# Products of the second cross-attention's weights made in the first stage's tail, and the experts' rows added to x by accumulating gathers

## The chip, the cores and the metric

The kernel runs on one core of one Trainium2 chip. The metric is the device time in microseconds (us) of one execution. The engines are PE (TensorE, matrix products), DVE (VectorE), ACT (ScalarE), POOL (GpSimd) and SP (SyncE, which here only issues DMAs). A DMA issued from SP or ACT is read by one of their queues; an indirect DMA is issued from POOL.

## The reference

`x` is 32 batches of 32 tokens of 512 numbers, 1024 tokens in all, `ctx` is 32 batches of 257 rows of 512. Two layers are added to `x`, one after the other:

```python
x = x + L0_xattn(layernorm(x), ctx, bias, ...)      # 16 heads, normalised q and k
x = x + L0_attn(layernorm(x), ...)                  # linear attention with a running sum
x = x + L0_ffn(layernorm(x), ...)                   # 8 experts, top 2 of each token, and a shared expert
x = x + L1_xattn(layernorm(x), ctx, ctx, mask, ...) # one head of 512
x = x + L1_attn(layernorm(x), ...)                  # causal, one head of 64
x = x + L1_ffn(layernorm(x), ...)                   # fp4 quantised products
```

The change touches the experts' last step and `L1_xattn`. There

```python
Q = q @ Wq.T + bq;  K = ctx @ Wk.T + bk;  V = ctx @ Wv.T + bv
attn = softmax(where(mask == 0, -inf, Q @ K.T / sqrt(512)))
out = (attn @ V) @ Wo.T + bo
```

Since there is one head, `Wq` and `Wk` enter as one product of 512x512, and so do `Wv` and `Wo`; the biases enter as three small vectors and one row (`bv` through `Wo`).

## The kernel before, in words

The program is four blocks of hand-written engine programs, one behind the other, `phase_a` to `phase_d`. In each block every engine has its own list of instructions, ordered by hand, with semaphores between them, and a block ends for all engines when the last of them is done. Tokens are worked on in 8 tiles of 128 (`TILES`), 4 batches each. `X` [128, 8, 512] stays in SBUF over all blocks.

**Phase a** is `L0_xattn`, `L0_attn` and the experts' routing. It is a software pipeline over the tiles: `iteration(i, own, nxt, past)` runs 20 slots (`SLOTS`), and slot k holds the attention unit k of tile i (16 units: scores L339, transposed probabilities L348 to L350, values L360 to L362), steps of `chain(i, k)` for tile i-1 at the slots of the table `AT` ("wo" at 0, "xT2" 3, "qkv" 7, "am" 9, "num" 10, "z" 11, "xT3" 14, "log" 15, "cum" 18), and half projections of keys and values for the next tile (L60 to L62). Iteration 7 has no next tile, so its late slots have no projections. Iteration 8 has only the chain of tile 7: small products on PE, each waiting for DVE and followed by it. PE executes its list strictly in order. A product of the chain goes to one PSUM bank, `misc`, guarded by the semaphore `misc_free`.

**Phase b** is the feed-forward stage with its experts. Expert results go to DRAM (`expert_out`, `ys_dram`), 15 groups of rows. Behind the last store POOL issues 16 indirect DMAs (L1291), two for each tile, which fetch the rows of each token into buffers `gathered`, and DVE adds each buffer to `X` (L1446), two additions for each tile.

**Phase c** is `L1_xattn` and `L1_attn`, over 4 pairs of tiles (`PAIRS`). The list `STAGES` sets the order on every engine: for r = 0 and 1 "xT4" (transposed normalised x), "g" (times the product of Wq and Wk), "hide" (mask), "s" (scores), "p" (softmax), "pT", "o" (times context), "stat4" and "norm4" (statistics and normalised tile of the next pair), "oT", "z" (times the product of Wv and Wo, added to X). The self-attention stages of the pair before stand between. Two things precede this in the first pair. SP loads, in this order, Wq and Wk with their biases (`first_consts`, semaphore `w_first`), the context of both tiles of pair 0 (each 2056 KB of `ctxT`, four pieces of `keys`, a `mask`; `load(0, r)`), and the remaining constants (`consts`, `w_in`), among them Wv and Wo. And PE makes the products: `first_products` (16 matmuls L1591 of 512 columns, 32 of one column L1601, 4 of one column L1605) ahead of "xT4", and `second_products` (16 of L1591, 4 of L1615) ahead of "pT". DVE moves the results out of PSUM (L1790, L1886 to L1888, L1828). POOL computes only the inverse deviations (L1727, L1728). DVE at "hide" waits for the context of its tile (both tiles, before it takes the first scores), and at "p" of pair 0 for all of `consts`.

**Phase d** is the quantised feed-forward stage.

Of the kernel before, what the change touches and what calls it, by code (L numbers as in the profile page):

```python
# [6 lines left out]
F32 = mybir.dt.float32  # L7
F32R = mybir.dt.float32r
# [16 lines left out]
K = 2  # L25
# [55 lines left out]
TAIL_AT = 5  # L81
KT_LATE = 4
# [18 lines left out]
def phase_a(nc, A, X, XN3T, chosen, slot_of, xs_dram, xs_out):  # L101
    with ExitStack() as ctx:
        sb = lambda n, s, d=F32: ctx.enter_context(nc.sbuf_tensor("pa_" + n, s, d))
        sem = lambda n: ctx.enter_context(nc.semaphore(n))
        wk = [sb("wk_hi", [P, C, D], F32R), sb("wk_lo", [P, C, D], F32R)]
        wv = [sb("wv_hi", [P, C, D], F32R), sb("wv_lo", [P, C, D], F32R)]
        wq = sb("wq", [P, C, D])
# [3 lines left out]
        ctx_hi = [sb(f"ctx_hi{r}", [P, C, KH * P], F32R) for r in range(2)]  # L111
        ctx_lo = [sb(f"ctx_lo{r}", [P, C, KH * P], F32R) for r in range(2)]
# [75 lines left out]
        slot_base = sb("slot_base", [P, E])  # L188
        bank = [ctx.enter_context(nc.psum_tensor(f"pa{b}", [P, 512], F32)) for b in range(8)]
        k_ps, v_ps, kt_ps, s_ps, pt_ps, pv_ps, misc = bank[0], bank[1], bank[2], bank[3:5], bank[5], bank[6], bank[7]  # L190

# [28 lines left out]
        zeroed, xs_sent = sem("a_zeroed"), sem("a_xs_sent")  # L220
        xn3_stored = sem("a_xn3")
# [23 lines left out]
        def iterations(eng, body):  # L245
# [5 lines left out]
            with eng.Fori(2, TILES - 1) as i:  # L251
# [8 lines left out]
                  (upto, A["upto"]), (slot_base, A["slot_base"])]  # L260

        with nc.Block() as block:

            @block.sync
            def _(sp):
# [26 lines left out]
                with sp.Fori(0, TILES - 1) as i:  # L292
                    for j in range(BT):
                        load_ctx(i + 1, j)
                    sp.wait_ge(zeroed, 16 * i + 16)
                    zero_slots(i + 1)

            @block.tensor
            def _(pe):
# [128 lines left out]

                def iteration(i, own, nxt, past):
                    for k in range(SLOTS):  # L430
                        if own and k < UNITS:
                            scores(i, k)
# [16 lines left out]
                        if half:  # L449
                            projected(*half)  # L450

# [12 lines left out]
            def _(act):  # L464
# [44 lines left out]

                def iteration(i, own, nxt, past):  # L510
                    for k in range(SLOTS):
# [22 lines left out]
                        if past and k == AT["log"]:  # L534
                            act.wait_ge(lg_ready, i)
                            act.activation(lgexp[:], lg[:], ACT.Exp, bias=lgmax[:], accum_out=lgsum[:]).then_inc(lgexp_ready, 1)

# [81 lines left out]
            def _(dve):  # L619
# [223 lines left out]
                def iteration(i, own, nxt, past):  # L843
                    step.restart()
                    for k in range(SLOTS):
# [12 lines left out]
                        if not own and nxt and k == TAIL_AT:  # L858
                            dve.wait_ge(tail_t, 1)
                            dve.tensor_copy(ktailT[:].rearrange("p c b -> p (c b)"), kt_ps[:, 0:C * B]).then_inc(tail_done, 1)  # L860
                        half = half_of(i, k, KT_LATE - 1, own, nxt)
# [83 lines left out]
def phase_b(nc, A, X, XN3T, chosen, slot_of, xs_dram, ys_dram, xs_out, q_dram):  # L945
    with ExitStack() as ctx:
# [27 lines left out]
        row_of = sb("row_of", [P, K * TILES], I32)  # L974
# [13 lines left out]
        gathered = [raw[m][:, c, :] for m in range(3) for c in range(C)] + [xs[r][:, m, :] for r in range(2) for m in range(HALF)]  # L988
# [15 lines left out]
        g_in = [sem(f"g_in{t}") for t in range(TILES // 2)]  # L1004
# [12 lines left out]
        with nc.Block() as block:  # L1017
# [254 lines left out]
            def _(pool):  # L1272
# [16 lines left out]
                for t in range(TILES):  # L1289
                    for k in range(K):  # L1290
                        pool.indirect_dma_start(gathered[K * t + k], None, ys_dram,  # L1291
                                                bass.IndirectOffsetOnAxis(row_of[:, K * t + k:K * t + k + 1], 0)).then_inc(g_in[t // 2], 16)

            @block.vector
            def _(dve):
# [146 lines left out]
                for t in range(TILES):  # L1442
                    if t % 2 == 0:
                        dve.wait_ge(g_in[t // 2], 16 * K * 2)
                    for k in range(K):
                        step(dve.tensor_tensor(X[:, t, :], X[:, t, :], gathered[K * t + k], ALU.add))  # L1446
# [11 lines left out]
def phase_c(nc, A, X, XN3T, prefetch):  # L1458
    with ExitStack() as ctx:
# [6 lines left out]
        wq, wk = (XN3T[:, :, m * D:(m + 1) * D] for m in range(2))  # L1466
        wv, wo, wqk, wvo = (sb(n, [P, C, D]) for n in ("wv", "wo", "wqk", "wvo"))
        bq, bk, bv = (sb(n, [P, C]) for n in ("bq", "bk", "bv"))
        bq_wide, bv_wide = sb("bq_wide", [P, C, P]), sb("bv_wide", [P, C, P])
        g_b, k_b, row_b = sb("g_b", [P, C]), sb("k_b", [P, C]), sb("row_b", [P, 1])  # L1470
# [30 lines left out]
        wide = sem("wide")  # L1501
        w_full, w_ready = sem("w_full"), sem("w_ready")
        b_full, b_ready = sem("b_full"), sem("b_ready")
# [9 lines left out]
        first_consts = [(ident, "ident"), (wq, "l1_wq"), (bq, "l1_bq"), (wk, "l1_wk"), (bk, "l1_bk"),  # L1513
                        (bv, "l1_bv")]
        consts = [(own_batch, "own_batch"), (ctx_tail, "ctx_tail_rows"), (wv, "l1_wv"), (wo, "l1_wo"), (bo, "l1_bo"), (bo2, "s_bo"), (aq, "s_wq"), (ak, "s_wk"),
                  (av, "s_wv"), (ao, "s_wo"), (aqk_b, "s_bqk"), (av_b, "s_bv"), (causal, "causal")]

# [22 lines left out]
        with nc.Block() as block:  # L1540

            @block.sync
            def _(sp):
# [9 lines left out]
                for dst, name in first_consts:  # L1553
                    sp.dma_start(dst if name in ("l1_wq", "l1_wk") else dst[:], A[name]).then_inc(w_first, 16)
                load(0, 0)
                load(0, 1)
                for dst, name in consts:
# [821 lines left out]
```

## Time and profile before

| | us |
|---|---|
| three timed runs, median (lowest to highest) | 1811.95 (1811.32 to 1812.8) |
| the profiled execution, its own time | 1815.98 |
| the profiled execution, its span | 1814.2 |
| phase a, from the span's start to the first work of phase b | 784.8 |
| phase b, to the first load of phase c | 485.1 |
| phase c, first load to phase d's first statistics (1522.3) | 252.3 |

All times of rows are those of the profiled execution, from the span's start. The time that the execution itself took is 1.8 us above its span. A matmul of float32 operands appears as two records, so "x32" of such a line is 16 matmuls; the ends of PE's records are modelled and overlap their followers.

### The profile page before, as it was taken

What the parts mean: (1) busy time and instruction counts of PE and PEld (TensorE: products, weight loads), DVE (VectorE), ACT (ScalarE), POOL (GpSimd) and SP (SyncE); (2) the same over time, 40 slices, a digit from 0 to 9 for tenths busy, and PEclk for the clock granted to TensorE, in tenths of its full rate; (3) what the DMA queues carried; (4) which work ended last, traced back from release to release, by engine and by line L of the source; (5) the groups of instructions that cost most, each with busy time, mean ns of one, the idle gap of its engine ahead of it and who ended that gap; (6) DMA issues with size and microseconds to landing.
All of it is one profiled execution on the core that took longest, in us unless ns stands there. A gap on an engine that the chain in (4) does not pass through costs nothing. (4 is left out here: it accounts for less than half of the span.)

```text
span 1814.2 us, 25436 instructions
## 1 busy us (share of the span) xinstructions
PE 1586.8 (87%) x8562; PEld 1276.9 (70%) x8562; DVE 1167.5 (64%) x2607; ACT 594.2 (33%) x1276; POOL 568.8 (31%) x417
## 2 busy tenths in 40 slices
PE   6999999999999999657989999992799884788897
PEld 2877878787878787445768888882545552678886
DVE  2456575757575757568878999994244445478673
ACT  2444444444444444132124555550011111311111
POOL 2643444444444442112022231214000002533242
PEclk9999999999999999769899999997799996799998
DMA  6220111111111110052325878864834431300000
GB/s 219 81 82 24 70 36 70 35 69 35 69 35 69 35 58 12 12 185 93 121 82 181 301 279 309 281 243 122 319 125 181 171 133 50 108 6 6 12 6 18
DMA packets 74751, 197.06 MB, mean 109 GB/s; under 512 B 7088, under 2 KB 26544, under 8 KB 67248
## 3 DMA queue, kind: packets, MB, share of 16 engines
q1 hardware_dynamic: 62608, 170.35, 26.1%
q10 hardware_dynamic: 9504, 17.31, 2.9%
q0 software_dynamic: 2560, 8.39, 1.4%
q8 instruction: 45, 0.74, 0.2%
q14 instruction: 34, 0.28, 0.0%
HBM read 173.21 MB, written 39.58 MB: 117 GB/s over the span
## 5 line engine op out<-in xcount | busy, mean ns | idle before, releaser
L560 POOL TENSOR_TENSOR pa_kinv<-pa_kn,pa_mhalf 128x16 f32<-128x16 f32 x64 | 186.5, 2914 | 240.8 <-DVE pa_kn L631 240.5
L1285 POOL TENSOR_TENSOR pb_hid_lo<-pb_gated,pb_hid_hi 128x256 fp32r<-128x256 f32 x60 | 69.1, 1165 | 216.0 <-ACT pb_hid_hi L1249 215.5
L698 DVE CUSTOM_DVE_ANT_0 pa_logit<-pa,pa_bias 128x257 f32<-128x257 f32 x128 | 54.1, 423 | 126.5 <-issue 125.7
L1315 DVE TENSOR_TENSOR pb_w_lo<-pb_raw,pb_w_hi 128x2048 fp32r<-128x2048 f32 x51 | 124.0, 2435 | 8.3 <-ACT pb_w_hi L1195 8.3
L60 PE MATMUL pb<-pb_xn_hi,pb_w_lo 128*128 128x256 f32 (+1 forms) x368 | 120.3, 327 | 9.7 <-DVE pb_w_lo L1315 9.7
L60 PE MATMUL pd<-pd_wgu_hi,pd_xT_lo 128*128 128x352 f32 x256 | 91.8, 359 | 35.8 <-DVE pd_xT_lo L2211 13.6
L500 ACT ACTIVATE pa_prob<-pa_logit,pa_nmax 128x257 f32<-128x257 f32 x128 | 65.4, 511 | 169.7 <-DVE pa_nmax L698 169.6
L62 PE MATMUL pb<-pb_xn_hi,pb_w_hi 128*128 128x256 f32 (+1 forms) x368 | 119.1, 324 | 0.0
L61 PE MATMUL pb<-pb_xn_lo,pb_w_hi 128*128 128x256 f32 (+1 forms) x368 | 119.0, 323 | 0.0
L1195 ACT ACTIVATE pb_w_hi<-pb_raw 128x2048 fp32r<-128x2048 f32 x51 | 97.5, 1915 | 57.9 <-PE pb L62 42.9
L60 PE MATMUL pa<-pa_wk_hi,pa_ctx_lo 128*128 128x512 f32 x256 | 108.3, 423 | 0.0
L60 PE MATMUL pa<-pa_wv_hi,pa_ctx_lo 128*128 128x512 f32 x256 | 106.9, 418 | 0.0
L62 PE MATMUL pa<-pa_wv_hi,pa_ctx_hi 128*128 128x512 f32 x256 | 101.1, 395 | 0.0
L61 PE MATMUL pa<-pa_wv_lo,pa_ctx_hi 128*128 128x512 f32 x256 | 100.8, 394 | 0.0
L62 PE MATMUL pa<-pa_wk_hi,pa_ctx_hi 128*128 128x512 f32 x256 | 100.7, 394 | 0.0
L61 PE MATMUL pa<-pa_wk_lo,pa_ctx_hi 128*128 128x512 f32 x256 | 99.9, 390 | 0.0
L61 PE MATMUL pd<-pd_wgu_lo,pd_xT_hi 128*128 128x352 f32 x256 | 89.8, 351 | 0.0
L62 PE MATMUL pd<-pd_wgu_hi,pd_xT_hi 128*128 128x352 f32 x256 | 89.6, 350 | 0.0
L477 ACT ACTIVATE pa_ksq<-pa 128x512 f32<-128x512 f32 x64 | 38.3, 598 | 149.7 <-PE pa L62 149.7
L554 POOL TENSOR_TENSOR pa_ctx_lo<-pa_ctx_raw,pa_ctx_hi 128x1024 fp32r<-128x1024 f32 x32 | 77.2, 2412 | 23.9 <-ACT pa_ctx_hi L470 23.9
L60 PEld LDWEIGHTS pb<-pb_xn_hi,pb_w_lo 128*128 128x128 f32 x368 | 70.9, 193 | 15.3 <-issue 9.8
L60 PEld LDWEIGHTS pd<-pd_wgu_hi,pd_xT_lo 128*128 128x128 f32 x256 | 54.1, 211 | 38.9 <-issue 32.1
(376 smaller groups left out, 4331.0 us busy)
## 6 DMA issues: line engine op xcount, KB each, us to landing
pb_raw<-experts SPq DMA_DIRECT2D x51, 1024.0 KB, 5.9
pc_ctxT<-ctxT SPq DMA_DIRECT2D x8, 2056.0 KB, 12.3
pa_ctx_raw<-ctxT SPq DMA_DIRECT2D x32, 512.0 KB, 3.9
pc_keys<-ctx SPq DMA_DIRECT2D x32, 512.0 KB, 12.8
pb_q_raw<-ffn_w ACTq DMA_DIRECT2D x33, 256.0 KB, 3.4
quantised<-pb_q_turn ACTq DMA_DIRECT2D x33, 256.0 KB, 2.5
XN3T<-expert_rows SPq DMA_DIRECT2D x15, 512.0 KB, 6.1
XN3T<-b SPq DMA_DIRECT2D x15, 512.0 KB, 5.1
```

What stands on the lines that cost most here:

```text
L60: pe.matmul(out, ll, rh, start=start, stop=False)
L61: pe.matmul(out, lh, rl, start=False, stop=False)
L62: return pe.matmul(out, lh, rh, start=False, stop=stop)
L477: act.activation(ksq[h][:], k_ps[:], ACT.Square).then_inc(k_sq, 1)
L500: act.activation(prob[r][:], logit[r][:], ACT.Exp, bias=nmax[r][:], scale=-1.0, accum_out=psum_[r][:]).then_inc(p_ready, 1)
L554: pool.tensor_tensor(ctx_lo[j % 2][:], ctx_raw[j % 2][:], cast(ctx_hi[j % 2][:]), ALU.subtract)\
L560: pool.tensor_tensor(dst, src, mhalf[0:src.shape[0], :], ALU.pow).then_inc(done, 1)
L698: dve.tensor_tensor_reduce(logit[r][:], s_ps[r][:, 0:LK], bias[:], -1.0, 3e38, ALU.add, ALU.min, nmax[r][:]).then_inc(l_ready, 1)
L1195: act.activation(w[m][0][:], raw[m][:], ACT.Copy).then_inc(w_hi[m], 1)
L1285: pool.tensor_tensor(hT[1][:, o, :], h[:, o, :], cast(hT[0][:, o, :]), ALU.subtract).then_inc(hid_lo, 1)
L1315: dve.tensor_tensor(w[m][1][:], raw[m][:], cast(w[m][0][:]), ALU.subtract).then_inc(w_lo[m], 1)
```

## The change

1. In phase a SP loads Wq, Wk, Wv, Wo (names `l1_...`, each 1024 KB) when PE has made the last projection, into the space of phase a's own weights. PE makes the products there: a product is a list of steps, `folded_step(q)`, of which steps 0 to 35 are one float32 matmul of 128x512 each (nine results of 4), and steps 36 to 44 make the bias columns (4 matmuls of one column each). The table `FOLD_AT` puts 20 steps in slots 8 to 19 of iteration 7 (one in each of 8 to 11, two in each of 12 to 19) and the rest in iteration 8. ACT moves each result out of PSUM and issues its store to the DRAM tensor `folded`. The bias columns stay in SBUF (`folded_bias`).
2. In phase c `first_products`, `second_products`, DVE's moves and the waits for them are gone. SP loads the two products from `folded`: the first in the place of Wq and Wk, the second with `consts`, behind the context loads.
3. The 16 gathers move from the end of phase b to the start of phase c, and each adds its rows to `X` directly (`compute_op=ALU.add`), so DVE's 16 additions and the buffers go. The two gathers of one tile must not overlap, so POOL waits between them (semaphore `added[i]`, one for each pair). DVE waits for `added[0]` ahead of the first statistics, and for `added[1]` to `added[3]` at "stat4" of pair 0.

The core of the diff:

```diff
+FOLDED = 2 * C + 1
+FOLD_STEPS = FOLDED * C + 2 * C + 1
+def fold_places():
+    places = [(0, k, False) for k in (*range(8, 12), *sorted(2 * [*range(12, SLOTS)]))]
+    places += 2 * [(1, 0, True)] + 4 * [(1, 0, False)]
+    for k, count in ((3, 1), (6, 1), (10, 1), (11, 4), (14, 1), (15, 3)):
+        places += count * [(1, k, False)]
+    places += (FOLD_STEPS - len(places)) * [(1, SLOTS - 1, False)]
...
 # phase_a, SP, behind its loop
+                sp.wait_ge(k_full, 8 * TILES)
+                sp.wait_ge(v_full, 8 * TILES)
+                for dst, src, done in ((l1_wq, "l1_wq", f_in[0]), (l1_wk, "l1_wk", f_in[0]),
+                                       (l1_wv, "l1_wv", f_in[1]), (l1_wo, "l1_wo", f_in[1])):
+                    sp.dma_start(dst[:], A[src]).then_inc(done, 16)
+                sp.wait_ge(folded_out, 16 * FOLDED)
...
 # phase_a, PE
+                def folded_step(q):
+                    n, c = divmod(q, C)
+                    start, stop = c == 0, c == C - 1
+                    if n < FOLDED:
+                        if q == 0:
+                            pe.wait_ge(f_in[0], 32)
...
+                        if n >= 2 and c == 0:
+                            pe.wait_ge(f_read, n - 1)
...
+                        mm = pe.matmul(f_ps[n % 2][:], left, right, start=start, stop=stop)
...
                     for k in range(SLOTS):
+                        folded_steps(i, k, True)
...
+                        folded_steps(i, k, False)
...
 # phase_a, ACT, behind a slot in which a result is complete
+                def folded_out_of(n):
+                    act.wait_ge(f_full, n + 1)
+                    act.activation(f_out[n], f_ps[n % 2][:], ACT.Copy, scale=float(D) ** -0.5 if n < C else 1.0)\
+                       .then_inc(f_read, 1)
+                    act.wait_ge(f_read, n + 1)
+                    act.dma_start(folded[n], f_out[n]).then_inc(folded_out, 16)
...
 # phase_b, POOL and DVE
-                for t in range(TILES):
-                    for k in range(K):
-                        pool.indirect_dma_start(gathered[K * t + k], None, ys_dram,
-                                                bass.IndirectOffsetOnAxis(row_of[:, K * t + k:K * t + k + 1], 0)).then_inc(g_in[t // 2], 16)
...
-                    for k in range(K):
-                        step(dve.tensor_tensor(X[:, t, :], X[:, t, :], gathered[K * t + k], ALU.add))
...
 # phase_c
-        first_consts = [(ident, "ident"), (wq, "l1_wq"), (bq, "l1_bq"), (wk, "l1_wk"), (bk, "l1_bk"),
-                        (bv, "l1_bv")]
+        first_consts = [(ident[:], A["ident"]), (wqk[:], folded[0:C].rearrange("c p d -> p c d"))]
...
+                def add_expert_rows(i):
+                    for k in range(K):
+                        if k > 0:
+                            pool.wait_ge(added[i], 16 * 2 * k)
+                        for t in (2 * i, 2 * i + 1):
+                            n = K * t + k
+                            pool.indirect_dma_start(X[:, t, :], None, ys_dram, bass.IndirectOffsetOnAxis(row_of[:, n:n + 1], 0),
+                                                    compute_op=ALU.add).then_inc(added[i], 16)
+
                 step.restart()
+                add_expert_rows(0)
                 for r in (0, 1):
                     inverse_deviation(0, r)
+                for i in range(1, PAIRS):
+                    add_expert_rows(i)
...
-                dve.wait_ge(w_first, 16 * len(first_consts))
+                dve.wait_ge(added[0], 16 * 2 * K)
```

PE in phase a's tail, from the end of iteration 7 ("cum", lines 406 and 407) to the output projection of the linear attention. Before:

```order
L407 MATMUL pa<-chosen,pa_ones 128x8
L367 MATMUL pa<-pa_wo,pa_oT 128x512 x4
L327 MATMUL pa<-pa_ident,pa_xn 128x128 x4
L382 MATMUL pa<-pa_xnT,pa_aq 64x128 x4
L382 MATMUL pa<-pa_xnT,pa_ak 64x128 x4
L384 MATMUL pa<-pa_av,pa_xnT 128x64 x4
L388 MATMUL pa<-pa_qk 128x128
L391 MATMUL pa<-pa_am,pa_va 64x128
L392 MATMUL pa<-pa_ones,pa_am 128x1
L367 MATMUL pa<-pa_ao,pa_numT 128x512
```

After:

```order
L441 MATMUL pa<-chosen,pa_ones 128x8
L482 MATMUL pa<-pa_l_wo,pa_l_wv 128x512 x6
L401 MATMUL pa<-pa_wo,pa_oT 128x512 x4
L482 MATMUL pa<-pa_l_wo,pa_l_wv 128x512 x4
L361 MATMUL pa<-pa_ident,pa_xn 128x128 x4
L482 MATMUL pa<-pa_l_wo,pa_l_wv 128x512 x2
L416 MATMUL pa<-pa_xnT,pa_aq 64x128 x4
L416 MATMUL pa<-pa_xnT,pa_ak 64x128 x4
L418 MATMUL pa<-pa_av,pa_xnT 128x64 x4
L422 MATMUL pa<-pa_qk 128x128
L425 MATMUL pa<-pa_am,pa_va 64x128
L426 MATMUL pa<-pa_ones,pa_am 128x1
```

The rows of line 482 are new; six of them stand ahead of the first product of the tail, four ahead of its first transposition, two ahead of the queries.

SP at the start of phase c, before and then after (`folded` is the DRAM tensor of the products):

```order
L1554 DMA pc_ident<-ident 128x128
L1554 DMA XN3T<-l_wq 128x4x512
L1554 DMA pc_bq<-l_bq 128x4
L1554 DMA XN3T<-l_wk 128x4x512
L1554 DMA pc_bk<-l_bk 128x4
L1554 DMA pc_bv<-l_bv 128x4
L1546 DMA pc_ctxT<-ctxT 128x4x1028
```

```order
L1643 DMA pc_ident<-ident 128x128
L1643 DMA pc_wqk<-folded 128x4x512
L1635 DMA pc_ctxT<-ctxT 128x4x1028
L1638 DMA pc_keys<-ctx 128x2x512 x4
L1640 DMA pc_mask<-mask 128x257
```

One weight of 1024 KB stands ahead of the context where two stood.

POOL at the start of phase c after the change (before it has only the four rows of veps and rstd here, and 16 gathers at the end of phase b):

```order
L1798 DMA X<-expert_out,row_of 128x512 x4
L1778 TENSOR_TENSOR pc_veps<-pc_mv,pc_eps 128x1
L1779 TENSOR_TENSOR pc_rstd<-pc_veps,pc_mhalf 128x1
L1778 TENSOR_TENSOR pc_veps<-pc_mv,pc_eps 128x1
L1779 TENSOR_TENSOR pc_rstd<-pc_veps,pc_mhalf 128x1
L1798 DMA X<-expert_out,row_of 128x512 x12
```

Twelve of the gathers now stand behind the first pair's inverse deviations.

## Rows read from the trace of the kernel before

**Rows 1.** The page's head.

```profile
span 1814.2 us, 25436 instructions
```

**Rows 2.** Windows: from:to, length, busy us of each engine, PEclk, DMA share, GB/s.

```profile
720.06:743.39 23.33, 18.53 (x128) 14.77 (x126) 20.12 (x88) 9.51 (x38) 1.35 (x3) 1.00 0.00 1
743.39:776.90 33.51, 18.91 (x60) 11.94 (x60) 12.18 (x41) 0.81 (x3) 4.12 (x7) 0.62 0.04 16
1240.28:1269.97 29.69, 0.00 (x0) 0.00 (x0) 11.15 (x16) 0.00 (x0) 16.31 (x16) 0.54 0.55 159
1269.97:1306.11 36.14, 26.23 (x104) 17.40 (x105) 6.79 (x18) 0.00 (x0) 1.56 (x4) 0.74 0.97 365
1322.40:1339.67 17.27, 17.27 (x44) 7.66 (x41) 5.67 (x15) 1.13 (x4) 0.00 (x0) 1.00 0.00 0
```

**Rows 3.** Timeline of PE, phase a's tail: start, length, line, tiles, [idle before].

```profile
720.06 0.60 PE L339 MATMUL pa<-pa_keysT,pa_qblock 128*128 128x257 f32 x2
...
743.39 5.37 PE L367 MATMUL pa<-pa_wo,pa_oT 128*128 128x512 f32 x8 [2.20 <-DVE pa_pos L803]
752.83 1.12 PE L327 MATMUL pa<-pa_ident,pa_xn 128*128 128x128 f32 x4 [4.08 <-DVE pa_xn L655]
...
775.86 0.60 PE L406 MATMUL pa<-pa_sel,pa_upto 128*128 128x8 f32 x2 [2.84 <-DVE pa_sel L787]
```

**Rows 4.** Timeline of PE at the start of phase c.

```profile
1279.88 15.97 PE L1591 MATMUL pc<-XN3T 128*128 128x512 f32 x32 [41.89 <-DMA pc_bv<-l_bv]
1295.69 3.63 PE L1601 MATMUL pc<-pc_bq,XN3T 128*128 128x1 f32 x32
1299.18 5.36 PE L1601 MATMUL pc<-pc_bk,XN3T 128*128 128x1 f32 x32
...
1308.08 8.87 PE L1583 MATMUL pc<-pc_xnT,pc_wqk 128*128 128x128 f32 x64
...
1322.40 14.00 PE L1591 MATMUL pc<-pc_wo,pc_wv 128*128 128x512 f32 x32
...
1346.60 1.44 PE L1575 MATMUL pc<-pc_ident,pc_o 128*128 128x128 f32 x8
```

**Rows 5.** Timeline of POOL: the last scatter of phase a.

```profile
781.17 0.96 POOL L582 DMA_INDIRECT expert_rows<-pa_xs,pa_slot_now  x1 [0.30 <-issue]
```

**Rows 6.** Timeline of POOL: the first gather, and one beside DVE's additions.

```profile
1243.03 0.99 POOL L1291 DMA_INDIRECT pb_raw<-expert_out,pb_row_of  x1 [12.82 <-DMA expert_out<-pb_gated]
...
1250.60 1.44 POOL L1291 DMA_INDIRECT pb_raw<-expert_out,pb_row_of  x1 [0.30 <-issue]
```

**Rows 7.** Timeline of DVE: last additions, softmax and transposed output of pair 0.

```profile
1266.61 2.87 DVE L1446 TENSOR_TENSOR X<-X,XN3T 128x512 f32<-128x512 f32 x4 [2.06 <-DMA XN3T<-expert_out,pb_row_of]
...
1323.65 0.15 DVE L1818 SCALAR_TENSOR_TENSOR pc_total<-pc_nmax,pc_total 128x1 f32<-128x1 f32 x1
...
1347.30 1.48 DVE L1832 COPY pc_oT<-pc 128x512 f32<-128x512 f32 x2 [4.58 <-PE pc L1575]
```

**Rows 8.** Timeline of SP's queue in phase c: the first and the last load.

```profile
1269.97 0.35 SPq L1554 DMA_DIRECT2D pc_ident<-ident  x1
...
1300.69 2.35 SPq L1558 DMA_DIRECT2D pc_causal<-causal  x1
```

**Rows 9.** DMA view of 1268 to 1310: the total, and the last load's landing.

```profile
DMA packets 6743, 14.43 MB, mean 344 GB/s; under 512 B 959, under 2 KB 1950, under 8 KB 6486
...
pc_causal<-causal SPq DMA_DIRECT2D x1, 64.0 KB, 11.7
```

**Rows 10.** Tile view of the experts' rows (expert_out), whole span.

```profile
DMA to landing us min/median/max: 2.8/3.5/3.9
```

**Rows 11.** Tile view of pb_q_raw, 256 KB loads on ACT's queue, 990 to 1215.

```profile
DMA to landing us min/median/max: 4.1/6.5/7.5
```

**Rows 12.** Tile view of pc_keys, 512 KB loads on SP's queue.

```profile
DMA to landing us min/median/max: 8.6/12.8/15.6
```

More of the change, by code:

```diff
@@ L81 @@
 TAIL_AT = 5
+FOLDED = 2 * C + 1
[6 more added lines that the diff above has]
+    places += (FOLD_STEPS - len(places)) * [(1, SLOTS - 1, False)]
+    table = {}
+    for q, at in enumerate(places):
+        table.setdefault(at, []).append(q)
+    return table
+FOLD_AT = fold_places()
 KT_LATE = 4
@@ L220, in phase_a @@
         zeroed, xs_sent = sem("a_zeroed"), sem("a_xs_sent")
+        f_in, f_wide = [sem(f"a_f_in{m}") for m in range(2)], sem("a_f_wide")
+        f_full, f_read, fb_full, folded_out = sem("a_f_full"), sem("a_f_read"), sem("a_fb_full"), sem("a_f_out")
         xn3_stored = sem("a_xn3")
@@ L508, in probs_copy, with folded_biases, folded_after @@
                     act.activation(pTtail[r][0:B, :], pt_ps[0:B, KH * P:KH * P + P], ACT.Copy).then_inc(pt_tail, 1)
+                def folded_out_of(n):
[4 more added lines that the diff above has]
+                    act.dma_start(folded[n], f_out[n]).then_inc(folded_out, 16)
+                def folded_biases():
+                    act.wait_ge(fb_full, 1)
+                    act.activation(folded_bias[:, 0:C], fb_ps[:, 0:C], ACT.Copy, scale=float(D) ** -0.5)
+                    act.activation(folded_bias[:, C:2 * C + 1], fb_ps[:, C:2 * C + 1], ACT.Copy)
+                def folded_after(i, k):
+                    last = [q for before in (True, False) for q in FOLD_AT.get((i - TILES + 1, k, before), ())]
+                    for q in last:
+                        if q < FOLDED * C and q % C == C - 1:
+                            folded_out_of(q // C)
+                        if q == FOLD_STEPS - 1:
+                            folded_biases()
                 def iteration(i, own, nxt, past):
@@ L1869, in at @@
                             if nxt and name == "stat4":
+                                if isinstance(i, int) and i == 0 and r == 0:
+                                    for n in range(1, PAIRS):
+                                        dve.wait_ge(added[n], 16 * 2 * K)
                                 statistics(i + 1, r)
@@ L2352, in program @@
         slot_of = ctx.enter_context(nc.sbuf_tensor("slot_of", [P, TILES, K], F32))
+        row_of = ctx.enter_context(nc.sbuf_tensor("row_of", [P, K * TILES], I32))
+        added = [ctx.enter_context(nc.semaphore(f"added{i}")) for i in range(PAIRS)]
+        folded_bias = ctx.enter_context(nc.sbuf_tensor("folded_bias", [P, 2 * C + 1], F32))
         xs_out = ctx.enter_context(nc.semaphore("xs_out"))
```

151 lines of the change are left out of this document (69 added, 82 removed).

## The prediction

> **What bounds the kernel now.** I read the page's head first: the span is 1814.2 us, 1.8 below the execution's own 1815.98 [rows 1]. Then windows around the two places that the change touches, then the timelines there. Phases a and b are bound by PE (busy most of each slice), except at their seams. Three seams matter. In the last slots of phase a PE is busy 18.53 of 23.33 us, and in the chain behind them 18.91 of 33.51 at a mean granted clock of 0.62: small products wait for DVE, at half speed [rows 2]. Between phase b's last work and phase c's first load, 29.69 us, PE does nothing at all; POOL gathers and DVE adds. And phase c begins with 36.14 us of loads and weight products at a DMA share of 0.97, and has 17.27 us of the second products in front of "pT". All this is serial for the whole kernel, because a block ends for all engines together.
>
> **Phase a's tail: added work.** Up to the tail's first product (L367 at 743.39) 22 steps are put in: 20 in slots 8 to 19 and two ahead of the product. The stretch begins at 720.06 [rows 3]. The same kind of matmul took 14.00/16 = 0.875 us at full clock [rows 4], so 22 make 19.2 us. Idle time to swallow them is 23.33 - 18.53 = 4.8 us, hence +14.4. The recorded ends overlap (two passes of 257 columns are recorded as 0.60, where 14.00/32 x 257/512 is 0.22 for each), so true idle is larger; I take +13. With longer slots the softmax chain between the engines no longer decides, PE does.
>
> Behind L367 there are 15 more such steps' places, and the order puts them where PE waited: 4 x 0.875 = 3.5 beside the 4.08 us before "xT2", 2.6 beside the 2.84 before "cum" [rows 3]. These cost nothing as long as they fit. Where they exceed their gap (two steps before the queries) they cost under 1 us. What they may bring: the granted clock there was 0.62, its levels being 1.2 and 2.4 GHz, and it fell while PE idled. With PE fed it should stay near the upper one; 18.91 us at 0.62 is 11.7 at 1.00, so up to 7.2 us come back. I take -6, between 0 and -7.
>
> Behind "cum" 32 matmuls of one column remain. They cost 3.63/16 = 0.23 to 5.36/16 = 0.34 us each [rows 4], 7.3 to 10.7 in all, plus two copies by ACT. Beside them ran, and still runs, the last selection and scatter: the last scatter is issued at 781.17 [rows 5], 4.3 us behind the window's end at 776.90, and phase b begins at 784.8, so 7.9 us of cover. Cost 0 to +3.5; I take +0.5. ACT's moves and stores of the nine results hide in an engine that is busy 9.51 of 23.33 us [rows 2]. SP's 4 MB of weights are issued while the DMA share is near zero. Sum for phase a: 13 - 6 + 0.5 = **+7.5**, range +3 to +18.
>
> **The seam between b and c.** POOL's first gather is issued at 1243.03 [rows 6]; it waited for the last store, so everything that phase b still owes is done by then. DVE's last addition ends at 1266.61 + 2.87 = 1269.48 [rows 7], and SP's first load of phase c follows at 1269.97 [rows 8], 0.5 later. Without gathers and additions the block can end at 1243.0 and SP starts at 1243.5: **-26.5**. This term is safe to about 1 us.
>
> **Phase c up to "oT" of pair 0.** I call the start of SP's loads S. Before, S is 1269.97, and DVE's copy "oT" starts at 1347.30 [rows 7], at S + 77.3. What comes behind is unchanged, so I ask when that copy starts now. Two paths lead to it.
>
> The loads. DVE's "p" waits for all constants. Before, 14.43 MB had landed [rows 9] at 1300.69 + 11.7 = 1312.4 [rows 8, 9], 42.4 us behind S, 0.34 MB per us. Now four weights (4.2 MB) go, two products and a row (2.4 MB) come, and 16 gathers of 256 KB (4.2 MB) share the same DMA engines: 16.8 MB, S + 49; the last gathers may come later, so S + 48. Bounds: 12.6 MB alone give S + 37, and an addition that moves its bytes twice S + 62. Behind "p" come some 2 us of its own, then from the end of the second products (1339.67) to the copy 7.6 us [rows 2, 7]. PE will have waited for these loads about 10 us and start slowly: I add 2. Together S + 60. The chain in front fits beside it: `added[0]` at S + 18, 3 us of normalisation, "xT4", "g" (8.87 us [rows 4], more at a low clock) and "s" end at about S + 41.
>
> The gathers. POOL issues one each 1.25 us (0.99 and a gap of 0.30) [rows 6] and now waits between the two of a tile. With L us from issue to landing, `added[0]` is complete at S + 3 + 2L, POOL starts the other twelve 3 us later, each pair takes L + 3.75, the last one 2L + 2.5; with DVE's statistics behind it "oT" is at S + 18 + 6L. An adding gather is nowhere in the trace. Nearest rows: alone and without addition 3.5 [rows 10]; loads of the same size on another queue beside SP's traffic 6.5, at most 7.5 [rows 11]; loads on SP's own full queue 12.8, at most 15.6 [rows 12]. These gathers are on a queue of their own beside SP's loads, so I take 7.5 until the loads end at S + 48, and 4 afterwards: `added[0]` at 18, the second pair's end at 33, the third's at 44, the last at about 57, and "oT" at S + 59. So both paths end near S + 60, and the stretch gains **-17**. With both at their lower bounds it is S + 50, -27; with L at 9.5 throughout S + 75, -2.
>
> **Sum.** +7.5 - 26.5 - 17 = -36. From 1815.98 that is 1780.0 for a profiled execution; it stood 4.0 above the median of the runs, so the median to expect is 1811.95 - 36 = **1776**.
>
> **Rivals.**
> 1. *The gathers are quick and the loads are not slowed.* For it: three quarters of the bytes are still HBM reads that were there before, and L is 3.5 alone. "oT" at S + 50: 1766.
> 2. *The gathers take the place of the weight products.* L of 9 to 10, between [rows 11] and [rows 12], as the DMA share is 0.97 there and an addition reads X too. "oT" at S + 75: 1811.95 + 7.5 - 26.5 - 2 = 1791.
> 3. *The tail of phase a is not hidden*: the clock stays low and the bias columns run at 0.34 us. +18 in place of +7.5: 1786.
> 4. *Slower than before: the addition itself is slow.* The mechanism is the six landings in a row on POOL's program, two for the first pair and four more behind it. It decides from 7.5 - 26.5 + (18 + 6L - 77.3) = 0, L = 13. With 15.6, the slowest landing in [rows 12], "oT" is at S + 112: +15, 1827. Against it: even the full queue's median is below 13, and the loads' pressure ends at S + 48.
> 5. *DVE's work holds up the issue of gathers.* One gather beside DVE's additions took 1.44 us to issue against 0.99 [rows 6]. Sixteen times 0.45 is +7 on the second path: 1783. DVE is busy only 6.79 of 36.14 us here [rows 2], so few would be hit. The Trainium skill (SBUF — State Buffer, section "SBUF: two separate sides" and its box on the trap) says that a DMA issued from GpSimd waits for its descriptors while DVE runs an operation that uses both ports, and gives 620 ns alone against 3100 ns beside one; by that, as an estimate, each of 16 issues would lose 2.5 us and the kernel would come out at about 1812. The trace shows a hold-up of a fifth of this at most, so the low chance stays.
>
> Against the whole idea of overlapping speaks one more page. The Trainium skill (DMA: Bandwidth & Descriptors, section on SWDGE vs HWDGE vs iDMA) says that an SDMA engine takes turns between its internal queues; by that a gather would get its turn early and rival 1 gain. The 6.5 us of [rows 11] against 3.5 show that turns are not free, and I keep 7.5.
>
> **Chances.** Forecast case (1768 to 1784) 0.50; rival 1 0.14; rival 2 0.17; rival 3 0.10; rival 5 0.03; rival 4 0.06, of which a third ends within 0.2% of before or above it only slightly. Anything within 0.2% (3.6 us, about what a measurement of this kernel can tell) of 1811.95 is no change. Faster 0.94, same 0.02, slower 0.04. The range that holds the time 8 times in 10 goes from a little below rival 1, 1763, to a little above rival 2, 1796; outside are rival 4 and the combinations of 2 and 3.
>
> **What the changed profile would show.** Phase a: the product behind "cum" at about 756 and not 743, clock above 0.9 in the chain, phase b's first work at about 792. If it is at 800 or more, rival 3 is right. The seam: first load of phase c within 1 us of the last store's landing. Phase c: the tile view of `X` and the experts' rows gives L directly; DVE's idle before its first statistics is S + 18 for L = 7.5. If DVE's wait ahead of the softmax of pair 0 is for a load, the first path decides; if it sits before the statistics at "stat4", the gathers do. What would make the prediction wrong: L above 10, or loads that slow down by more than the gathers' own bytes.

## The result and the profile after

| | median us (lowest to highest) | ratio to before, 95% interval |
|---|---|---|
| before | 1812.8 (1811.32 to 1816.37) | |
| after | 1800.84 (1799.59 to 1803.18) | 0.9931 [0.9916, 0.9945] |

The direction was right and the size wrong: 12 us gained where 36 were forecast, and the time lies above the range. The page's head of the kernel after answers to [rows 1]:

```profile
span 1799.0 us, 25429 instructions
```

One thing must be taken out before two profiles are compared: the time up to the change varies from execution to execution. A part of it is in the first products on PE. The timeline of PE at the start of the program, before and then after:

```profile
15.42 6.36 PE L458 MATMUL pa<-pa_wk_hi,pa_ctx_tail 128*32 128x512 f32 x8 [15.42 <-DVE pa_wv_lo L879]
```

```profile
15.42 5.03 PE L536 MATMUL pa<-pa_wk_hi,pa_ctx_tail 128*32 128x512 f32 x8 [15.42 <-DVE pa_wv_lo L984]
```

The scores of slot 8, the last point ahead of the change, start at 718.57 before and at 715.75 after, and over all profiles of this study between 712.99 and 719.10. I call that point Z and count from it. Span less Z is 1095.6 before and 1083.3 after: -12.4, not the -15.2 of the spans. Counting from Z does not remove all of it. From Z to phase b's first load, where before, e2 and e9 (below) have the same program, they take 66.3, 63.8 and 64.3 us, and phase b takes 458.3 to 458.6 us in most kernels without the gathers at its end, but 456.4 in e4 and 460.9 in e8. So a difference of 2 to 3 us between two profiles shows little by itself.

**Phase a.** Windows of the kernel after (length, busy us of PE, PEld, DVE, ACT, POOL, PEclk, DMA share, GB/s): from Z to the first product of the tail, from there to the end of "cum", and the rest. They answer to [rows 2].

```profile
715.75:753.25 37.50, 37.50 (x183) 24.52 (x183) 23.25 (x101) 13.03 (x44) 2.92 (x5) 1.00 0.08 31
753.25:784.00 30.75, 28.00 (x99) 14.32 (x97) 10.92 (x34) 3.20 (x7) 2.55 (x6) 0.89 0.13 50
784.00:796.00 12.00, 11.45 (x65) 11.36 (x64) 2.16 (x10) 0.24 (x2) 2.02 (x2) 0.60 0.16 62
```

The last 9 us of the third window alone:

```profile
787.00:796.00 9.00, 8.45 (x40) 8.36 (x40) 0.00 (x0) 0.24 (x2) 2.02 (x2) 0.50 0.15 58
```

The timeline of PE there, answering to [rows 3] (L401 was L367, L495 makes the bias columns), and POOL's last scatter, answering to [rows 5]:

```profile
715.75 0.65 PE L373 MATMUL pa<-pa_keysT,pa_qblock 128*128 128x257 f32 x2
...
753.25 3.60 PE L401 MATMUL pa<-pa_wo,pa_oT 128*128 128x512 f32 x8
...
773.15 4.26 PE L482 MATMUL pa<-pa_l_wo,pa_l_wv 128*128 128x512 f32 x6
...
783.86 3.06 PE L495 MATMUL pa<-pa_l_b,pa_l_wk 128*128 128x1 f32 x24
786.77 6.96 PE L495 MATMUL pa<-pa_l_b,pa_l_wq 128*128 128x1 f32 x32
793.60 1.84 PE L495 MATMUL pa<-pa_l_b,pa_ctx_raw 128*128 128x1 f32 x8
796.29 0.59 PE L1272 MATMUL pb<-chosen,pb_ones 128*128 128x8 f32 x2 [0.85 <-DVE pb_ones L1516]
```

```profile
788.70 0.96 POOL L682 DMA_INDIRECT expert_rows<-pa_xs,pa_slot_now  x1 [0.31 <-issue]
```

PE has no idle time left in the first window, and the tail's first product comes at Z + 37.5 instead of Z + 24.8: +12.7. From there to the end of "cum" it takes 30.8 us instead of 33.5. Behind it the columns take 11.6 us (783.86 to 795.44; their rows overlap and add up to 11.9), most of them at a granted clock of 0.50. Phase b's first load is issued at 795.98, Z + 80.2, before at 784.83, Z + 66.3: phase a costs **+13.9**.

The 33.5 us are not a firm number. Two kernels below, e2 and e9, leave phase a as it was before, and the same chain took 31.0 and 31.5 us in their profiles, at a mean granted clock of 0.69 and 0.64:

```profile
738.20:769.20 31.00, 16.42 (x60) 10.84 (x60) 12.16 (x41) 0.81 (x3) 4.13 (x7) 0.69 0.04 17
741.47:772.96 31.49, 16.90 (x60) 11.17 (x60) 12.16 (x41) 0.81 (x3) 4.13 (x7) 0.64 0.04 17
```

Beside those two profiles the change costs phase a 16.5 and 16.0 us, and the chain gains 0.2 to 0.7 us.

**The seam.** The first load of phase c, answering to [rows 8]:

```profile
1254.31 0.35 SPq L1643 DMA_DIRECT2D pc_ident<-ident  x1
```

That is Z + 538.6, before Z + 551.4: -12.8, so the seam itself gives -12.8 - 13.9 = **-26.7**.

**Phase c.** S is 1254.31. The timeline of DVE (L1824 is the first instruction behind a wait for the adding gathers, L1876 the softmax, L1887 "oT"), answering to [rows 7]:

```profile
1279.42 0.06 DVE L1824 MEMSET pc_fence<- 128x1 f32 x1 [23.91 <-DMA X<-expert_out,row_of]
...
1299.98 0.15 DVE L1876 SCALAR_TENSOR_TENSOR pc_total<-pc_nmax,pc_total 128x1 f32<-128x1 f32 x1
...
1331.97 0.06 DVE L1824 MEMSET pc_fence<- 128x1 f32 x1 [29.33 <-DMA X<-expert_out,row_of]
...
1333.86 1.25 DVE L1887 COPY pc_oT<-pc 128x512 f32<-128x512 f32 x2
```

PE has "o" ready and transposed at S + 56.7 (1309.61 + 1.44), and waits for that copy:

```profile
1309.61 1.44 PE L1665 MATMUL pc<-pc_ident,pc_o 128*128 128x128 f32 x8
1334.58 6.00 PE L1716 MATMUL pc<-pc_wvo,pc_oT 128*128 128x512 f32 x8 [23.53 <-DVE pc_oT L1887]
```

The wait for the gathers has taken the place of the second product of weights. "oT" is at S + 79.6, before at S + 77.3: **+2.2**, forecast was -17. The timeline of POOL shows the row of landings, answering to [rows 6]:

```profile
1256.08 1.63 POOL L1798 DMA_INDIRECT X<-expert_out,row_of  x1 [14.79 <-DVE pc_pTtail L1917]
1258.01 1.56 POOL L1798 DMA_INDIRECT X<-expert_out,row_of  x1 [0.30 <-issue]
1268.49 1.53 POOL L1798 DMA_INDIRECT X<-expert_out,row_of  x1 [8.93 <-DMA X<-expert_out,row_of]
...
1292.43 1.54 POOL L1798 DMA_INDIRECT X<-expert_out,row_of  x1 [6.45 <-DMA X<-expert_out,row_of]
...
1304.21 1.54 POOL L1798 DMA_INDIRECT X<-expert_out,row_of  x1 [4.70 <-DMA X<-expert_out,row_of]
...
1320.61 1.54 POOL L1798 DMA_INDIRECT X<-expert_out,row_of  x1 [9.33 <-DMA X<-expert_out,row_of]
```

Each gather takes 1.54 us and a gap of 0.30 to issue, not 0.99 and 0.30. The fourth landing, before 1304.21, was quick, 4.70 behind the end of the last issue; the fifth took 9.33 again, although all loads of pair 0 had landed. SP's queue suggests why: it had just started the context of pair 1.

```profile
1307.63 0.40 SPq L1635 DMA_DIRECT2D pc_ctxT<-ctxT  x1
```

Counted from the start of the last issue, as the L of the prediction is, the six landings that POOL and DVE waited for took 10.5, 9.1, 8.0, 6.2, 10.9 and 9.5 us, 9.0 in the mean.

The rest of the kernel gives back 1.8 us: 13.9 - 26.7 + 2.2 - 1.8 = -12.4.

### The profile page after: what moved, and what is told of

It is laid out like the page before. It is cut to its first block and busy times, and to the rows that moved or that the text cites. A ratio compares the mean times of both kernels' runs of the same rounds, so it can differ in the third digit from the quotient of the medians.

```text
span 1799.0 us, 25429 instructions
## 1 busy us (share of the span) xinstructions
PE 1579.7 (88%) x8562; PEld 1270.8 (71%) x8562; DVE 1149.5 (64%) x2580; ACT 599.7 (33%) x1287; POOL 576.3 (32%) x417
## 5 line engine op out<-in xcount | busy, mean ns | idle before, releaser
L60 PEld LDWEIGHTS pb<-pb_xn_hi,pb_w_lo 128*128 128x128 f32 x368 | 70.9, 193 | 15.4 <-issue 9.8
## 6 DMA issues: line engine op xcount, KB each, us to landing
pc_keys<-ctx SPq DMA_DIRECT2D x32, 512.0 KB, 13.9
```

The source lines that it names most:

```text
L60: pe.matmul(out, ll, rh, start=start, stop=False)
```

## The experiments

All times of marks are given behind Z or S of the same profile, one profile for each kernel. Each run stands beside runs of the kernel before on the same chip. The marks of all profiles in us:

| | Z | S | "oT" behind S | span less Z |
|---|---|---|---|---|
| before | 718.57 | 1269.97 | 77.3 | 1095.6 |
| after | 715.75 | 1254.31 | 79.6 | 1083.3 |
| e1 | 718.39 | 1284.35 | 48.1 | 1088.6 |
| e2 | 713.38 | 1235.53 | 79.9 | 1066.6 |
| e3 | 719.10 | 1257.87 | 55.4 | 1061.7 |
| e4 | 712.99 | 1249.44 | 58.8 | 1061.8 |
| e5 | 718.30 | 1257.32 | 70.9 | 1078.5 |
| e6 | 715.64 | 1254.43 | 69.3 | 1073.0 |
| e7 | 718.34 | 1253.24 | 78.8 | 1079.7 |
| e8 | 718.67 | 1256.17 | 59.4 | 1055.7 |
| e9 | 716.66 | 1239.38 | 82.7 | 1066.9 |

**One half each.** The first kernel keeps phase b's end and phase c's start of gathers and additions as they were, the second keeps the products of weights in phase c:

```diff
 # e1_fold_only, phase b and phase c
+                        pool.indirect_dma_start(gathered[K * t + k], None, ys_dram,
+                                                bass.IndirectOffsetOnAxis(row_of[:, K * t + k:K * t + k + 1], 0)).then_inc(g_in[t // 2], 16)
...
+                        step(dve.tensor_tensor(X[:, t, :], X[:, t, :], gathered[K * t + k], ALU.add))
...
-                add_expert_rows(0)
...
-                dve.wait_ge(added[0], 16 * 2 * K)
 # e2_gather_only, phase a and phase c
-                        folded_steps(i, k, True)
...
-                        folded_steps(i, k, False)
...
+                            second_products()
...
+                first_products()
```

> Products in phase a's tail and stored, gathers and DVE's additions left at the end of phase b as before. Theory G (in the changed kernel the six landings of adding gathers in a row decide the start of phase c, and hide what the folded products give): phase a is 13.9 us longer from slot 8 of iteration 7 to phase b, as in the changed kernel; phase c starts about 11 us later than before; without gathers 'oT' of pair 0 is at S + 48 instead of S + 79.6 (S is SP's first load there), bound by 12.6 MB of loads. Sum -15: about 1797, ratio 0.992. Rival L (the loads decide in any case, S + 60 or later): -3, about 1809, ratio 0.998.

> Only the gathers that add move to phase c; the weight products stay in phase c as before (one semaphore is shared to make room, nothing else). Theory G: the seam gives -26.7, phase a is as before, and the gathers (last addition at S + 78) run beside the products, whose own 'oT' was at S + 77.3: 'oT' at S + 79 to 81. Sum about -24: 1788, ratio 0.987, faster than the full change. Rival R (the folded products are needed for the gain): the gathers' contention delays weights and products by 10 us or more, 'oT' at S + 90: about 1799, ratio 0.993.

Measured: e1 1807.43 us, ratio 0.9952 [0.9934, 0.997]; e2 1784.02 us, ratio 0.9843 [0.9804, 0.9883]. Span less Z is 7.0 below before for e1 and 29.0 for e2. Their sum is 36; together they give 12.4. The missing 24 us are an interaction (by the ratios of the runs about 25). That 36 is also what I had forecast for both is chance: 5 of e2's 29.0 us lie in phases a and d, which it leaves alone, and e1 loses 7.6 us behind "oT" that nobody forecast. In e2 "oT" is at S + 79.9, and it waits for PE alone; the gathers (4.9/7.5/12.7 us to land) lie wholly under the products:

```profile
1309.00 0.06 DVE L1762 MEMSET pc_fence<- 128x1 f32 x1 [0.28 <-DVE pc_bo L1830]
...
1315.46 1.48 DVE L1834 COPY pc_oT<-pc 128x512 f32<-128x512 f32 x2 [4.49 <-PE pc L1564]
```

In e1 "oT" is at S + 48.1:

```profile
1332.44 1.48 DVE L1885 COPY pc_oT<-pc 128x512 f32<-128x512 f32 x2 [6.22 <-PE pc L1676]
```

That is 29.2 us sooner than before, for 14.2 us more in phase a: about the 15 us expected. The time gained only half of that, because from "oT" to phase d e1 took 182.6 us against 175.0 before. PE was busy longer there, at a lower mean granted clock (0.86 and 0.90). Windows of e1 and of before:

```profile
1332.44:1515.02 182.58, 157.29 (x954) 99.52 (x954) 86.24 (x218) 15.81 (x56) 9.15 (x24) 0.86 0.40 150
1347.30:1522.29 174.99, 149.77 (x954) 93.42 (x954) 86.22 (x217) 15.79 (x56) 9.12 (x24) 0.90 0.41 156
```

No run shows whether the edit or chance set that clock. So phase c can reach "oT" 29 us sooner without the products, or carry the gathers for nearly nothing beside them (+2.6); in the changed kernel the two do not add up.

**The addition left out.** The gathers as in the change, but as plain copies (so `X` gets the experts' rows in place of the sum: the addition to x is left out), and then plain gathers into 16 buffers with DVE's additions in phase c, where no gather waits for another:

```diff
 # e3_plain
-                            pool.indirect_dma_start(X[:, t, :], None, ys_dram, bass.IndirectOffsetOnAxis(row_of[:, n:n + 1], 0),
-                                                    compute_op=ALU.add).then_inc(added[i], 16)
+                            pool.indirect_dma_start(X[:, t, :], None, ys_dram, bass.IndirectOffsetOnAxis(row_of[:, n:n + 1], 0)).then_inc(added[i], 16)
 # e4_buffers, POOL and DVE
-                            pool.wait_ge(added[i], 16 * 2 * k)
...
+                            pool.indirect_dma_start(fetched[n], None, ys_dram,
+                                                    bass.IndirectOffsetOnAxis(row_of[:, n:n + 1], 0)).then_inc(added[i], 16)
...
+                            step(dve.tensor_tensor(X[:, t, :], X[:, t, :], fetched[K * t + k], ALU.add))
```

> The changed kernel with plain gathers into X in place of adding ones, same order and same waits: the addition is left out, so the output is another. Theory G1 (the addition itself is dear: issue 1.54 us, twice the DMA time for a byte): issue falls to 0.95 us, issue to landing from 8 to 11 to 4 to 7 us, 'oT' of pair 0 from S + 79.6 to about S + 60: -19 against the changed kernel, 1782. Rival G2 (all is sharing with SP's loads, the addition costs nothing): landings stay at 8 us or more, 'oT' at S + 76, 1797.

> The changed kernel with 16 plain gathers into 16 buffers in phase c, 12 of them issued in a row with no wait between them, and DVE's 16 additions back, placed in its idle time of pair 0. Theory G: no landing waits for another, 'oT' of pair 0 at S + 52, bound by the loads: about 1774, ratio 0.979. Rival L (the loads decide and the gathers' bytes slow them): S + 65 to 70, about 1788.

Measured: e3 1780.96 us, ratio 0.9806 [0.9772, 0.9839]; e4 1782.34 us, ratio 0.9826 [0.9791, 0.9862]. Span less Z is 1061.7 and 1061.8, 21.5 below the changed kernel. The same row of waits with plain copies ends 24 us earlier ("oT" at S + 55.4): issue mostly 0.95, landing 3.3/6.1/7.7 against 4.7/7.9/10.6 (shortest/median/longest of the 16). That is theory G1.

```profile
1311.38 0.06 DVE L1823 MEMSET pc_fence<- 128x1 f32 x1 [6.84 <-DMA X<-expert_out,row_of]
...
1313.27 1.25 DVE L1886 COPY pc_oT<-pc 128x512 f32<-128x512 f32 x2
```

e4 lies between its two theories (S + 52, and S + 65 to 70). The additions on DVE cost nothing there, for DVE would have waited: from the softmax to "oT" it takes 10.4 us with them and 10.4 without (e6, below). "oT" is at S + 58.8, and what sets it is the last load, at S + 48.3:

```profile
1297.76 0.16 DVE L1876 SCALAR_TENSOR_TENSOR pc_total<-pc_nmax,pc_total 128x1 f32<-128x1 f32 x1 [2.56 <-DMA pc_causal<-causal]
...
1308.20 1.26 DVE L1887 COPY pc_oT<-pc 128x512 f32<-128x512 f32 x2
```

This left two readings of the 21 us: that the landings stand in a row, with pair 1's loads on top, or that an addition's bytes are dear as such.

**The loads of pair 1 held back.**

```diff
 # e5_hold: SP, ahead of the loads of pair 1
+                for n in range(1, PAIRS):
+                    sp.wait_ge(added[n], 16 * 2 * K)
```

> The changed kernel with one wait more: SP starts pair 1's context loads only when all 16 adding gathers have landed. In the changed kernel those loads started at 1307.63 (S + 53) and the last adding gathers took 9 to 10 us beside them; the copy 'oT' came at S + 79.6. Theory W (a row of six landings on POOL, the last of them lengthened by pair 1's loads): the last two landings shrink from about 10 to about 5.5 us each, DVE's wait at 'stat4' ends near S + 69 and 'oT' comes at S + 71. Pair 1's loads then start near S + 68, 6.3 MB at 0.35 MB per us, and land by S + 87, just ahead of the time at which DVE wants them (23 us behind 'oT'). The time is 8 us below the changed kernel's 1800.8, about 1793. Rival V (the addition itself is slow, pair 1's loads have no part in it): the landings stay at 8 to 10 us, 'oT' stays at S + 79, and the loads, started at S + 78, are late: about 1805.

Measured: 1798.5 us, ratio 0.9923 [0.9895, 0.995]. The time is not the 8 us lower that theory W wanted: the intervals of e5 and of the changed kernel overlap, and span less Z is 1078.5, 4.7 below the changed kernel. The mark inside phase c is clearer. "oT" is at S + 70.9, as theory W said to 0.1:

```profile
1319.09 1.54 POOL L1800 DMA_INDIRECT X<-expert_out,row_of  x1 [4.62 <-DMA X<-expert_out,row_of]
...
1326.33 0.06 DVE L1826 MEMSET pc_fence<- 128x1 f32 x1 [20.73 <-DMA X<-expert_out,row_of]
```

The fifth landing takes 4.62 behind its issue instead of 9.33. The collision with pair 1's loads is real and worth 8.7 us at "oT". Some of it is given back: those loads are issued at S + 69.3, and from "oT" to phase d 2.3 us are lost, no more than two profiles can differ by.

**Another order on POOL.** The same adding gathers, but a wait is for rows issued two pairs earlier:

```diff
 # e6_order
-                for i in range(1, PAIRS):
-                    add_expert_rows(i)
+                for i, k in ((0, 0), (1, 0), (0, 1), (2, 0), (1, 1), (3, 0)):
+                    add_expert_rows(i, k)
...
+                for i in (2, 3):
+                    add_expert_rows(i, 1)
```

> The changed kernel with POOL's adding gathers in another order and nothing else changed: first rows of pairs 0 and 1, second rows of pair 0, first rows of pair 2, second of pair 1, first of pair 3, the inverse deviations, second rows of pairs 2 and 3. The same 16 gathers with the same addition and the same bytes, but a wait on POOL is for gathers issued two pairs earlier, so landings overlap. Theory W (the chain of six landings in a row decides, not the addition's bytes): first statistics at S + 26 to 28, last addition landed by S + 48, DVE's wait at 'stat4' is gone or short, the softmax waits for the last load, and 'oT' is at S + 58 to 61: 20 us below the changed kernel, about 1781. Rival B (the addition's bytes slow everything that shares the DMA engines, whatever the order): the last load lands at S + 60 or later and 'oT' at S + 71 or later: 1792 or more.

Measured: 1791.73 us, ratio 0.9876 [0.9849, 0.9903]; span less Z 1073.0, 10.3 below the changed kernel. Both theories have a part, and the time is nearly B's. The row of landings is off the path (the last gather is issued at 1294.88, S + 40.4; there is no wait at "stat4"). But now the last load decides: it comes at S + 58.9, and "oT" at S + 69.3:

```profile
1313.33 0.16 DVE L1876 SCALAR_TENSOR_TENSOR pc_total<-pc_nmax,pc_total 128x1 f32<-128x1 f32 x1 [2.30 <-DMA pc_causal<-causal]
...
1323.75 1.48 DVE L1887 COPY pc_oT<-pc 128x512 f32<-128x512 f32 x2 [5.70 <-PE pc L1665]
```

The DMA view from S to that point, for this kernel (1254:1311), and the same view of e4 with its plain gathers (1249:1297). Columns: queue, packets, MB, share of the time of 16 engines; q0 carries the gathers, q1 SP's loads.

```profile
DMA packets 8480, 16.78 MB, mean 294 GB/s; under 512 B 786, under 2 KB 1763, under 8 KB 8478
...
q1 hardware_dynamic: 6174, 12.56, 63.1%
q0 software_dynamic: 2304, 4.20, 39.8%
```

```profile
DMA packets 7536, 16.82 MB, mean 350 GB/s; under 512 B 815, under 2 KB 1838, under 8 KB 7534
...
q1 hardware_dynamic: 6254, 12.60, 71.7%
q0 software_dynamic: 1280, 4.20, 22.9%
```

The same 4.20 MB take 0.398 x 57 = 22.7 us of all 16 engines with the addition, in 2304 packets, and 0.229 x 48 = 11.0 us without it, in 1280. SP's loads took about the same of the engines in both (36.0 and 34.4 us). The Trainium skill (Collectives: The Full Stack, section "Stop ④ — SDMA + CCE: where bytes move and the add happens") describes an addition on the way, from HBM to HBM, as "read-read-write with the add free in between". The trace agrees as far as it goes: DVE's additions are gone, and the DMA engines' time for these rows of 2 KB is 2.1 times that of a plain copy, which a second read would explain. No run separates the read from the addition. The last load lands accordingly: S + 37.2 without gathers (e1), S + 48.3 with plain ones (e4), S + 58.9 with adding ones (e6), steps of 11.1 and 10.6.

**The bias columns.** Only the step that joins the two biases is left of the one-column matmuls:

```diff
 # e7_nobias
-                    else:
+                    elif q == FOLD_STEPS - 1:
```

> The changed kernel without the 32 matmuls of one column behind 'cum' in phase a (bias columns of the first product; they stay unset, so this part of the computation is left out). Theory P (these matmuls, 11.9 us where 7.9 us of other work cover them, delay phase b by 4 us): phase b starts 4 to 5 us earlier after slot 8 and the time is about 1796. Rival Q (phase b's start is set by the last scatter and the stores of the products, the matmuls are covered): no change, 1801.

Measured: 1798.75 us, ratio 0.9904 [0.9873, 0.9935]; span less Z 1079.7, 3.6 below the changed kernel. Phase b's first load comes 3.66 us behind the last scatter (issued at 791.28), as before the change (781.17 and 784.83), and no longer behind PE:

```profile
794.94 0.34 SPq L1126 DMA_DIRECT2D pb_raw<-experts  x1
```

In the changed kernel it came 7.28 us behind the scatter. The columns cost 3.6 us.

**Versions that beat both.** The scores hold terms that are the same for every key of a query, made from the key bias; the softmax cancels them. They need 20 of the column matmuls, and 4 more in each "s" stage. Without them, on top of the buffers (e8) and on top of e2 (e9):

```diff
 # both
-                            pe.matmul(ps[:, 300:301], xnT[r][:, c, :], k_b[:, c:c + 1], start=c == 0, stop=c == C - 1)
...
-                        step(dve.tensor_scalar(krow[r][:], ps[:, 300:301], row_b, scale, ALU.add, ALU.mult))
 # e8_best
-FOLD_STEPS = FOLDED * C + 2 * C + 1
+FOLD_STEPS = FOLDED * C + C
 # e9_gather_best
-                    for col, w, b in ((0, wk, bq), (C, wq, bk)):
+                    for col, w, b in ((0, wk, bq),):
```

> The kernel of the buffers (plain gathers, additions on DVE) without the terms of the scores that are the same for every key of a query: the softmax cancels them, so the 16 one-column matmuls with Wq and the 4 that join the two biases go from phase a's tail, and 4 of one column with one DVE operation go from each of the 8 'scores' stages. Theory P (the bias columns delay phase b where they exceed their cover): the tail behind 'cum' falls from 11.9 to about 3 us of PE work, phase b starts 4 us earlier after slot 8, and each 'scores' stage is up to 0.5 us shorter: 1782.3 - 4 - 2 = about 1776. Rival: phase b's start is bound elsewhere and the shorter stages hide: 1782.

> The kernel that only moves the gathers (adding gathers, products of the weights still made in phase c) without the same terms: 20 one-column matmuls (5.4 us and the joined biases) go from the first products, and 4 from each of 8 'scores' stages. In that kernel PE waits for loads again before 'pT', so the first gain may end in that wait. If PE's products set the time of 'oT': 1784.0 - 6 - 2 = about 1776. If the loads set it (theory: a byte of an adding gather takes twice the DMA time, so the last load comes near S + 60): only the 'scores' stages gain, about 1782.

Measured: e8 1776.21 us, ratio 0.9777 [0.9749, 0.9805], the lowest of all, though its interval overlaps that of e4 (0.9791 to 0.9862); e9 1785.72 us, ratio 0.9842 [0.9816, 0.9868], not faster than e2. In e8 phase b's first load is at Z + 76.6 (80.2 in the changed kernel), and "oT" to phase d takes 169.6 us against 174.7 in e4, more than the 2 us expected. In e9 the 20 matmuls fall into a wait, as its second theory had it: PE is done sooner and waits 8.80 us for the last load, which comes at S + 54.8. Then the 16 matmuls of the second product take 16.91 us at a mean granted clock of 0.79; in e2, where no such wait stands ahead of them, they took 14.00 at 1.00.

```profile
1294.23 16.91 PE L1580 MATMUL pc<-pc_wo,pc_wv 128*128 128x512 f32 x32 [8.80 <-DMA pc_causal<-causal]
```

## Why the prediction went wrong, step by step

- **13 us for 22 steps ahead of the tail's product**: right, +12.7.
- **-6 us of clock given back**: too much. To the end of "cum" 2.7 us came back beside the profile of before, and 0.2 to 0.7 beside e2 and e9, which run the same chain. The mean granted clock rose from 0.62 to 0.89, and PE is busy 28.00 of 30.75 us, so the steps that I had put into gaps for nothing probably filled more than the gaps; no run was aimed at that.
- **+0.5 for the bias columns**: under-priced, +3.6 (e7). They took 11.6 us, above my upper 10.7, at a mean clock of 0.60. The cover I had nearly right: the last scatter is issued 4.7 us behind the end of "cum", before 4.3, and phase b could begin 3.66 behind that, 8.4 in all. It began 12.0 behind "cum": 3.6. Phase a in all is +13.9 against +7.5 (+16 beside e2 and e9), inside its own range of +3 to +18.
- **-26.5 at the seam**: right, -26.7.
- **The load path, "oT" at S + 60**: good for the changed kernel, where PE has everything ready for "oT" at S + 56.7 (the softmax runs at S + 45.7 without waiting, so the last load was there ahead of my S + 48; many gathers came after the loads). Its upper bound, an addition that moves its bytes twice, S + 62, is near what e6 shows: S + 58.9.
- **The gather path, "oT" at S + 59**: this is the step that failed; it was at S + 79.6. The formula and its row of six landings were right, and the sign that I had named for this path, a wait at "stat4", is there; its terms were too small. In S + 18 + 6L the 18 became 25.3, and the six landings took 54.2 us in place of about 41. (1) An issue with the addition takes 1.84 us with its gap and not 1.25; all 16 issues lie on the path, 16 x 0.59 = 9.4 us, if a landing comes later by as much as its own issue is longer. No row of before has an issue with an addition; I took the row of a plain gather for it. (2) "L = 4 once the loads have ended" held for no landing: the fourth took 6.2, and even with pair 1's loads held back (e5) the last two took 6.2 and 5.4. I had looked for the end of pair 0's loads and not for what is issued next on the same queue: pair 1's loads start as soon as "o" of pair 0 is done, at S + 53, beside the last two landings. 8.7 us, shown by e5. (3) Some 2.5 us of the 20.6 are left. 1.3 of them are the first issue, at S + 1.8 where the formula has S + 0.5; no run was aimed at the rest.
- **The rivals.** Rival 2 ("the gathers take the place of the weight products") is what happened. Its L of 9 to 10 was right for the six landings on the path (mean 9.0; 7.9 is the median of all 16); with the longer issues "oT" came at S + 79.6 and not S + 75. Rival 4 had the mechanism, its landings were too long. Rival 3 was partly true (phase a +13.9, between my +7.5 and its +18). I held them apart as cases, and they came together: 1791 + 6.4 (phase a) + 4.6 ("oT") - 1.8 (the rest) = 1800. Of rival 5 nothing is seen, but it was hardly put to the test: the issues take 1.53 to 1.63 us, and DVE was waiting during most of them. (The estimate of about 1812 there was also mis-summed: 16 times 2.5 us more on a path that stood 1 us below the other gives about 1815.)

Shown by runs are the interaction (e1, e2), that the row of landings ends 24 us earlier without the addition (e3, in which it also escapes pair 1's loads), the part of pair 1's loads (e5), of the order (e6), of the DMA time of the added bytes (e4, e6) and of the bias columns (e7). That the issue costs 9.4 us at "oT" is counted from the rows of POOL and was not isolated: e3 removes the longer issue and the doubled bytes together.

## What to carry to other kernels

When one edit moves work under a stretch and another takes that stretch away, they must be priced together: the gathers moved under the weight products gave 29 us, the products moved away gave 7, both together 12. Where a transfer moves under a stretch, ask which loads the queue issues next when that stretch gets shorter, not only which ones stand there now. And a DMA that adds is cheap where other work covers it (e2) and dear on a critical path; with 16 buffers and an engine that waits anyway, plain copies and DVE's additions were 18 us faster in the medians (1782.34 and 1800.84, on two chips; by the ratios 19). The products folded into phase a bring little beside this: e4 is no faster than e2 within the intervals (0.9826 and 0.9843). e8 beats e9 clear of them (0.9777 and 0.9842), but there the buffers and the folded products come together. A kernel with the buffers and the products left in phase c was not run.

## What was not expected of the hardware

- A gather with addition takes 1.54 us to issue against mostly 0.95 without, and twice the time of the DMA engines for each byte (22.7 and 11.0 us for 4.20 MB).
- In the DMA view its packets are 1.8 times as many for the same bytes (2304 and 1280).
- Matmuls of one column took 0.13 us per record at first (3.06 us for 24) and 0.22 later (6.96 for 32). The granted clock of the stretch is 0.60 in the mean and 0.50 from 787 on, though PE was busy 11.45 of 12.00 us.
- The time to Z varies by 6 us between executions of nearly the same instructions (712.99 to 719.10), which is half of the change's effect. The first products vary by less than 2 us of it (4.93 to 6.55). Counted from Z, phase c began at 538.6, 538.8, 539.0 and 538.8 in four kernels with the same phases a and b (after, e3, e5, e6), whose Z differed by 3.5, but at 536.5 in a fifth (e4).
